# One stretch of 64-row products for each pair of heads, with the maxima turned by VectorE and DMAs, in a gated cross-attention and mixture-of-experts block

## The chip, the cores and the metric

The kernel runs on 1 core of one Trainium2 chip. The metric is the device time of one execution in microseconds, as the median of several runs. The engines are TensorE (PE, its weight loads PEld), VectorE (DVE), ScalarE (ACT), GpSimd (POOL) and SyncE (SP, which here only issues DMAs).

## The reference

```python
x = x + tanh(g_xattn) * attention(layernorm(x), ctx, ctx, wq, wk, wv, mk, mv, wo, biases)
x = x + tanh(g_ffn) * (moe_top2(layernorm(x)) + shared_swiglu(layernorm(x)))
# attention: q = x wq + bq; k = [ctx wk + bk, mk]; v = [ctx wv + bv, mv]
#            softmax(q k^T / 8) v per head, then wo, bo
```

x and ctx are 8 sequences of 256 tokens of width 128; there are 16 heads of width 64; each head sees the 256 keys of its sequence and 128 learned memory keys. The feed-forward part has 8 experts of width 176, two of them per token, scaled by 2.5, and a shared one of width 352. All is in 32-bit floats.

## The kernel before, in words

The tokens go in 4 blocks of 512 (two sequences), each block in 8 pairs of heads: 32 pairs in all. Products that need full precision are made of three products of high and low parts (`fp32r` operands). The stages of a pair `gp` have one letter each, and each engine runs its letters in an order that `turns` sorts out of tables of due times (`PE_TURN`, `ACT_TURN`, `DVE_TURN`, `POOL_TURN`, with exceptions in `FIRST_...`, `LAST_...`, `LATE_...`); an entry (1, t) means: for pair n at time n + t, in units of a pair. Semaphores do the rest.

- Q, K (`project`): q and k of the pair, both heads (128 rows), 3 matmuls each of 128x128 by 512; ScalarE copies the high part out, VectorE the low part (`high`, `low`). V (`values`, L559): values of two heads' groups.
- M (`scores`, L574): 4 units c = 0..3 a pair. A unit has the plain scores of 128 queries against 384 keys, for both heads: two matmuls of 64 rows, one in each half of the array. They serve only for the maximum over the keys (`maximum`, L1056, VectorE, negated).
- N (`shifts`, L585): the maxima, one column for a unit and head in `nmax`, are turned to a row over the queries by TensorE, 4 matmuls with the identity, and ScalarE copies the rows (partitions 0 and 64) to `shift` (`shift_out`, L848).
- S (`scores_t`): 3 products j a pair, keys on the partitions (j = 0 the memory keys, L604; 1 and 2 the others, L614), precise, of 64 rows, both heads in the two halves of the array. Each begins with two matmuls of `top_row` with `shift` (L600), which put minus the maximum under all scores. E (`exps`, L862): ScalarE takes the exponential of each product into `probs`, which has two slots.
- A (`weigh`, L630 and L637): the values' products, in plain 32-bit, both heads in the two column halves of the array, into `bank_o`; T (`out_raw`) copies it out.
- D (`add_keys`, L1331 and L1335): GpSimd adds the three parts of the probabilities; P (`sum_keys`, L651), every second pair, sums over the keys with a column of ones, four products in the four column quarters. R (`invert`, L1067): reciprocals, in 8 pieces for every four pairs; SP broadcasts them over the partitions (`broadcast`, L452, two DMAs of 128 KB a pair); C and B: GpSimd multiplies and takes the low part, H: ScalarE the high part; O (`project_out`, L663), every fourth pair.
- c, x, Z, L, G: turning back of context, input, attention output and second layer norm, and the router's logits, once a block. f...: the feed-forward part, 56 chunks of 9 matmuls (L700, L724).

PSUM has `double[0..2]` of two banks each, `bank_o` and `bank_s`. The score units are in doubles 2, 0, 2, 1 and the products in 0, 1, 0; Q and K take one bank each of double 2, V too. A user of a bank waits for the one before it in TensorE's order (`left`, `take_double`).

TensorE's order in a pair is: product 0, product 1, two score units of the next pair, the values' products, (P), the other two score units, product 2, V, N, Q, (O and the turn-backs), K. SP's order is a loop over the groups of four pairs: four broadcasts, with the loads of the FFN weights between.

## Time and profile before

| | us |
|---|---|
| median of 3 runs | 507.63 (507.61 to 512.73) |
| the profiled execution | 509.5 |
| its span, first to last instruction | 507.6 |
| TensorE busy | 491.7 (97%) |
| VectorE busy | 349.8 (69%) |
| ScalarE busy | 289.2 (57%) |
| GpSimd busy | 355.6 (70%) |

The profile is of one execution; the span is what the rows below cover, and the time of the execution has 1.9 us around it. The first pair's products begin at 24.15 us and the attention's last products end at 370.90 us; from there on the stream is that of the feed-forward part. Matmuls are pipelined, so durations of single matmuls overlap; the chain of waits gives what each group adds.

### The profile page before, as it was taken

The numbers are of one execution on the slowest core, as the hardware profiler recorded it, in microseconds if no ns is written. First come the engines' busy times: TensorE is split into PE (matmuls) and PEld (weight loads), VectorE is DVE, ScalarE is ACT, GpSimd is POOL, SyncE is SP. The second block draws the span as 40 slices with busy tenths as digits, with TensorE's granted clock in tenths as the row PEclk, the third lists the DMA queues.
The fourth block names the chain that finished last, engine by engine and source line by source line (L and its number), as shares of the span: only waits on it lengthen the run. The fifth ranks groups of instructions, "written<-read, shape, count | busy, mean of one in ns | idle before, by whom it ended". The sixth has DMA issues, their size and how long they took to land.

```text
span 507.6 us, 9325 instructions
## 1 busy us (share of the span) xinstructions
PE 491.7 (97%) x3463; PEld 352.9 (70%) x3467; DVE 349.8 (69%) x628; ACT 289.2 (57%) x429; POOL 355.6 (70%) x280
## 2 busy tenths in 40 slices
PE   7899999999999999999999999999999999998997
PEld 5666766667676666767666676767667777787885
DVE  3665668557566765766785577777989769668762
ACT  3454556554673655566465655655676674465553
POOL 3263657794498579749866993984999786865663
PEclk9899999999999999999999999999999999999999
DMA  8600000500320150041007303203700610000000
GB/s 289 174 0 2 2 1 9 77 0 1 52 34 2 13 71 1 1 58 28 1 3 133 93 1 47 37 3 49 113 1 1 77 29 0 1 21 1 1 23 21
DMA packets 19517, 18.66 MB, mean 37 GB/s; under 512 B 3224, under 2 KB 14608, under 8 KB 19472
## 3 DMA queue, kind: packets, MB, share of 16 engines
q1 hardware_dynamic: 18272, 15.95, 18.3%
q10 hardware_dynamic: 1200, 2.12, 1.3%
q8 instruction: 28, 0.46, 0.4%
q14 instruction: 17, 0.14, 0.1%
HBM read 8.62 MB, written 1.05 MB: 19 GB/s over the span
## 4 chain that ended last, share of the span: by engine, by line
PE 80%; DVE 7%; DMA 4%; issue 3%; ACT 3%; POOL 1%; SPq 0%; DVEq 0%; ACTq 0%; POOLq 0%
PE double L700 11%; PE bank_o L637 10%; PE double L546 8%; PE double L614 8%; PE double L574 7%; PE bank_o L630 6%; PE double L559 5%; PE bank_o L724 5%; PE double L600 5%; PE double L604 4%; PE bank_o L663 3%; PE bank_s L651 3%; DMA probs<-in_L_xattn_mk 2%; PE double L585 2%; DMA r_bc<-recip 2%
## 5 line engine op out<-in xcount | busy, mean ns | idle before, releaser
L1056 DVE TENSOR_REDUCE nmax<-double 128x2 fp32r<-128x768 f32 x128 | 116.5, 952 | 60.4 <-PE double L574 60.4
L862 ACT ACTIVATE probs<-double 128x1024 f32<-128x1024 f32 x96 | 95.9, 1025 | 41.8 <-PE double L614 31.9
L1331 POOL TENSOR_TENSOR psum_keys<-probs 128x1024 f32<-128x1024 f32 x32 | 76.3, 2385 | 34.1 <-PE bank_s L651 17.3
L1335 POOL TENSOR_TENSOR psum_keys<-psum_keys,probs 128x1024 f32<-128x1024 f32 x32 | 76.8, 2401 | 21.3 <-ACT probs L862 18.2
L1380 POOL TENSOR_TENSOR qk<-ffn_work,qk 128x512 fp32r<-128x512 f32 x42 | 54.5, 1301 | 25.2 <-ACT qk L937 25.0
L1341 POOL TENSOR_TENSOR o_raw<-o_raw,r_bc 128x512 f32<-128x512 f32 x32 | 41.8, 1315 | 34.5 <-DMA r_bc<-recip 34.4
L637 PE MATMUL bank_o<-probs,v_sb 128*64 128x256 f32 x512 | 60.9, 379 | 0.0
L637 PEld LDWEIGHTS bank_o<-probs,v_sb 128*64 128x64 f32 x512 | 36.7, 137 | 32.1 <-issue 14.0
L869 ACT ACTIVATE o_raw<-bank_o 128x512 f32<-128x512 f32 x32 | 19.1, 598 | 69.1 <-PE bank_o L637 66.6
L614 PEld LDWEIGHTS double<-qk 64*128 64x128 f32 x768 | 54.6, 185 | 4.2
L614 PE MATMUL double<-qk 64*128 64x256 f32 x768 | 56.0, 277 | 0.0
L700 PE MATMUL double<-xT,wqk 128*128 128x512 f32 x192 | 54.1, 398 | 0.5 <-DVE v_sb L1187 0.3
L929 ACT ACTIVATE ffn_work<-double 128x512 f32<-128x512 f32 x56 | 33.2, 594 | 31.0 <-PE double L700 30.7
L574 PE MATMUL double<-qk 64*128 64x384 f32 x256 | 42.3, 389 | 5.1 <-DVE qk L1034 2.8
L1029 DVE SCALAR_TENSOR_TENSOR qk<-double,bq,qk 128x512 fp32r<-128x512 f32 x32 | 24.0, 751 | 33.7 <-ACT qk L838 33.7
L724 PE MATMUL bank_o<-qk,wvs 128*128 128x512 f32 x112 | 43.8, 397 | 0.0
L574 PEld LDWEIGHTS double<-qk 64*128 64x128 f32 x256 | 21.0, 184 | 31.4 <-issue 25.5
L600 PE MATMUL double<-shift,top_row 64*128 64x512 f32 x192 | 41.5, 428 | 1.0 <-issue 0.7
L700 PEld LDWEIGHTS double<-xT,wqk 128*128 128x128 f32 x192 | 35.6, 188 | 9.4 <-DVE v_sb L1187 1.2
L1345 POOL TENSOR_TENSOR oT<-o_raw,oT 128x512 fp32r<-128x512 f32 x32 | 41.4, 1306 | 0.0
L700 PE MATMUL double<-xT,cT 128*128 128x512 f32 x144 | 41.0, 393 | 0.0
L1187 DVE TENSOR_TENSOR ffn_work<-double,ffn_work 128x512 f32<-128x512 f32 x42 | 28.7, 686 | 17.2 <-PE double L700 11.7
(174 smaller groups left out, 895.3 us busy)
## 6 DMA issues: line engine op xcount, KB each, us to landing
r_bc<-recip SPq DMA_DIRECT2D x64, 128.0 KB, 3.8
x_tok<-in_x SPq DMA_DIRECT2D x4, 256.0 KB, 5.4
ffn_work<-in_ctx SPq DMA_DIRECT2D x4, 256.0 KB, 8.4
out<-ffn_work SPq DMA_DIRECT2D x3, 256.0 KB, 2.3
ffn_work<-in_L_ffn_w_gate SPq DMA_DIRECT2D x1, 704.0 KB, 6.0
ffn_work<-in_L_ffn_w_up SPq DMA_DIRECT2D x1, 704.0 KB, 6.6
bv_room<-in_L_ffn_w_down SPq DMA_DIRECT2D x8, 88.0 KB, 3.6
probs<-in_L_xattn_wq_w ACTq DMA_DIRECT2D x1, 512.0 KB, 4.0
```

The lines of the kernel that those rows point to most:

```text
L574: ins = nc.tensor.matmul(bank[:, hh, 0:T], q_of(gp, 0)[rows, c * P:(c + 1) * P], k_high(gp)[rows, at:at + T], start=True, stop=True)
L600: nc.tensor.matmul(bank[:, hh, :], top_row[heads[hh], :], shift[heads[hh], gp % 2, :], start=True, stop=False)
L614: ins = nc.tensor.matmul(bank[:, hh, cols], keys[rows, :], q_of(gp, qs)[rows, cols], start=False, stop=(bb == BB - 1 and k == 2))
L637: ins = nc.tensor.matmul(bank_o[hh * DK:(hh + 1) * DK, cols], v_sb[:, g % 2, 2 * bb + j - 1, at:at + DK], probs[:, slot, j, hh, cols], sta ...
L700: ins = nc.tensor.matmul(bank, gate_up(w, ws, chunk(n)), xT[:, xs, block(n // NJ)], start=(k == 0), stop=(k == 2))
L724: ins = nc.tensor.matmul(bank_d[:, :], wd_parts[wpart][:, chunk(n), :], hid_parts[:, n % RING, hs, :], start=(n % NJ == 0 and k == 0), sto ...
L862: nc.scalar.activation(probs[:, gp % PSLOT, j, :, :], double_of("S", n)[:, :, :], ACT.Exp).then_inc(att["exped"], 1)
L1056: nc.vector.tensor_reduce(nmax[:, gp % 2, c:c + DK + 1:DK], double_of("M", n)[:, :, 0:T], axis=AX.X, op=ALU.max, negate=True).then_inc(att ...
L1331: nc.gpsimd.tensor_tensor(total, at[:, 0], at[:, 1], ALU.add).then_inc(att["summed1"], 1)
L1335: nc.gpsimd.tensor_tensor(total, total, at[:, 2], ALU.add).then_inc(att["summed"], 1)
L1341: nc.gpsimd.tensor_tensor(o, o, r_bc[:, gp % RSLOT, :], ALU.mult).then_inc(att["normed"], 1)
L1380: nc.gpsimd.tensor_tensor(hid_parts[:, n % RING, 1, :], hid[n % RING], hid_parts[:, n % RING, 0, :].bitcast(F32), ALU.subtract).then_inc(f ...
```

## The change

TensorE's order becomes one stretch of 64-row products a pair: score unit 0 of the next pair, product 0, product 1, unit 1, product 2, units 2 and 3; then the values' products, (P), K, (O), Q, V. In five of eight pairs unit 0 is put behind product 0. Units 0, 1 and 2 of a pair all take double 1 and unit 3 takes double 2; the products take doubles 0, 2, 0. V goes to `bank_o`.

The maxima no longer pass TensorE. VectorE writes them to a few spare columns of double 1 in PSUM (`nmax_of`), then makes of them two BF16 parts, a copy and a difference, and turns the small tile with its own 32x32 `transpose` (`turn_maxima`). SP sends the rows with four DMAs (`rows_in`) to partitions 0, 32, 64 and 96 of `shift`, now BF16, where `top_row` has four rows of ones. The products with them come last in product 0 (so that its other six matmuls don't wait) and first in products 1 and 2. ScalarE's copy `shift_out` is gone.

`probs` has one slot in place of two; `o_raw` has eight (two of them in `spare`); the key sums P and K follow the values' products. SP's order comes from a table as well (`SP_TURN`): the rows of each pair (N), the broadcasts (B), and the loads of weights. The FFN's first chunk of products is due ahead of the last pair's products, and TensorE waits there for less (`up`); its accumulators `bank_g` and `bank_u` are laid over doubles 0 and 1 otherwise. Most due times are set anew. The second layer norm's copy for the router gets a turn of its own (J).

```diff
-PSLOT = 2
-OSLOT = 6
+OSLOT = 8
...
-PE_TURN = {"h": [(8 * NBLK, -4.65), (8 * NBLK, -0.69), (8 * NBLK, -0.44), (8 * NBLK, -0.3)], "c": [(8, -4.14)], "w": [(8 * NBLK, -4.035), (8 * NBLK, 0.66)], "b": [(8 * NBLK, -2.02)], "x": [(8, -2.14)],
-           "Q": [(1, -1.26)], "K": [(1, -1.08)], "V": [(1, -1.32)],
-           "M": [(1, -0.82), (1, -0.8), (1, -0.45), (1, -0.43)], "N": [(1, -0.27)],
-           "S": [(1, 0.0), (1, 0.09), (1, 0.59)], "A": [(1, 1.22), (1, 1.3), (1, 1.38)],
-           "P": [(2, 2.47)], "O": [(4, 8.86)], "Z": [(8, 14.86)], "L": [(8, 17.86)], "G": [(8, 18.86)]}
-ACT_TURN = {"t": [(8 * NBLK, -9)], "c": [(8, -4.06)],
+PE_TURN = {"h": [(8 * NBLK, -4.65), (8 * NBLK, -0.69), (8 * NBLK, -0.44), (8 * NBLK, -0.3)], "c": [(8, -4.3)], "w": [(8 * NBLK, -4.035), (8 * NBLK, 0.66)], "b": [(8 * NBLK, -2.02)], "x": [(8, -2.3)],
+           "K": [(1, -1.34)], "Q": [(1, -1.27)], "V": [(1, -1.13)],
+           "M": [(1, -1.0), (1, -0.8), (1, -0.69), (1, -0.67)],
+           "S": [(1, 0.02), (1, 0.11), (1, 0.22)], "A": [(1, 0.36), (1, 0.45), (1, 0.54)],
+           "P": [(2, 2.63)], "O": [(4, 8.7)], "Z": [(8, 14.7)], "L": [(8, 17.7)], "G": [(8, 18.7)]}
...
+SP_TURN = {"N": [(1, -0.44)], "B": [(4, 5.82), (4, 5.83), (4, 6.35), (4, 6.48)]}
...
+            "Q": [(1, -1.2)], "K": [(1, -1.27)], "E": [(1, 0.12), (1, 0.22), (1, 0.34)], "T": [(1, 0.63)],
...
+            "M": [(1, -0.95), (1, -0.76), (1, -0.64), (1, -0.55)], "T": [(1, -0.45)],
...
+             "W": [(1, -1.69)], "D": [(1, 0.34), (1, 0.57)], "C": [(4, 6.2), (4, 6.33), (4, 6.92), (4, 7.05)],
...
+SHORT = [n for n in range(2, PAIRS) if n % NPAIR in (2, 3, 4, 6, 7)]
...
-        probs = sb("probs", [P, PSLOT, 3, 2, BLK])
+        probs = sb("probs", [P, 3, 2, BLK])
+        spare = sb("spare", [P, 2 * HD + D + 2 * P])
         psum_keys = sb("psum_keys", [P, 2, 2, BLK])
         v_sb = sb("v_sb", [P, 2, CH, GW])
-        shift = sb("shift", [P, 2, BLK], F32R)
-        nmax = sb("nmax", [P, 2, DK + CH], F32R)
-        o_raw = sb("o_raw", [P, OSLOT, BLK])
+
+        shift = sb("shift", [P, 2, BLK], BF16)
+
+        nmax_2 = sb("nmax_2", [P, PART], BF16)
+        nmax_t = sb("nmax_t", [P, PART], BF16)
+        o_raw = sb("o_raw", [P, OSLOT - 2, BLK])
...
+        def nmax_of(gp):
+
+
+            return bank_o[:, 0:2 * CH] if gp == 0 else double[1][:, 0, T:T + 2 * CH]
...
-        S_DOUBLE, M_DOUBLE = (0, 1, 0), (2, 0, 2, 1)
-
-
-
-        SINGLE = {"c": 0, "x": 1, "V": 0, "Q": 1, "K": 0, "b": 1, ("V", 0): 1, ("V", 2): 1}
-        FIRST = {("c", 0), ("b", 0), ("x", 0)}
+        S_DOUBLE, M_DOUBLE = (0, 2, 0), (1, 1, 1, 2)
+
+
+
+        SINGLE = {"c": 3, "x": 3, "Z": 3, "L": 3, "G": 3, "O": 3, "V": 6, "Q": 5, "K": 4, "b": 5, ("V", 0): 4, ("V", 1): 5, ("c", 0): 4, ("x", 0): 5}
...
+                def rows_in(gp):
+
+                    after(sp, att["turned"], gp)
+
+                    after(sp, att["scored_t"], 3 * (gp - 2) + 2)
+                    for b in range(P // PART):
+                        row = shift[0:1, gp % 2, b * PART:(b + 1) * PART]
+                        dst = bass.AP(row.tensor, row.offset, [[PART * row.ap[0][0], 4], [P, CH], [1, PART]])
+                        sp.dma_start(dst, nmax_t[b * PART:b * PART + 4 * CH, :]).then_inc(row_in[gp % 2], 16)
...
+                for t, n in turns(SP_TURN, {}, LAST_SP, {}, last=[(20.7, "gu", 0), (PAIRS - 1.8, "wd", 0), (PAIRS - 0.9, "sel", 0)]):
+                    if t == "N": rows_in(n)
+                    if t == "B":
+                        after(sp, att["recip_done"], RECIPS * (n // GRP) + RECIPS - 1)
+                        broadcast(n)
+                    if t == "gu": load_gate_up()
+                    if t == "wd": load_down()
+                    if t == "sel": load_selector()
...
+                        after(pe, att["parted1"], gp - 1)
...
-                def shifts(gp):
-
-                    bank = double_of("M", CH * gp + CH - 1)[:, 0, :]
-                    after(pe, att["maxed"], CH * gp + CH - 1)
-                    if gp == 0:
-                        pe.wait_ge(loads["rows_set"], 2)
-                    for c in range(CH):
-                        ins = nc.tensor.matmul(bank[0:DK + 1, c * P:(c + 1) * P], nmax[:, gp % 2, c:c + DK + 1], ident_r[:, :],
-                                               start=True, stop=True)
-                    ins.then_inc(att["shift_tr"], 1)
-
                 def scores_t(n):
 
                     gp, j = divmod(n, 3)
                     p = gp % NPAIR
                     bank = take_double(pe, "S", n)
                     if j == 0:
-                        after(pe, att["shifted"], gp)
                         after(pe, att["q_lo"], gp)
                         after(pe, att["k_lo"], gp)
                     heads = [slice(hh * DK, (hh + 1) * DK) for hh in range(2)]
-                    for hh in range(2):
-                        nc.tensor.matmul(bank[:, hh, :], top_row[heads[hh], :], shift[heads[hh], gp % 2, :], start=True, stop=False)
+
+                    def less_maxima(start, stop):
+                        for hh in range(2):
+                            ins = nc.tensor.matmul(bank[:, hh, :], top_row[heads[hh], :], shift[heads[hh], gp % 2, :], start=start, stop=stop)
+                        return ins
+
                     if j == 0:
                         for k, (ks, qs) in enumerate(((0, 0), (0, 1), (1, 0))):
                             for hh, rows in enumerate(heads):
-                                ins = nc.tensor.matmul(bank[:, hh, :], mem_k[rows, p, ks, :], q_of(gp, qs)[rows, :],
-                                                       start=False, stop=(k == 2))
+                                nc.tensor.matmul(bank[:, hh, :], mem_k[rows, p, ks, :], q_of(gp, qs)[rows, :],
+                                                 start=(k == 0), stop=False)
+
+                        after(pe, row_in[gp % 2], gp // 2, 16 * P // PART)
+                        if gp == 0:
+                            pe.wait_ge(loads["rows_set"], 4)
+                        ins = less_maxima(False, True)
                     else:
+                        less_maxima(True, False)
...
+                        after(pe, att["exped"], 3 * PAIRS - 4)
+                        pe.wait_ge(mid["gu_lo"], len(SPLIT) - 1)
+                    if n == 1:
+
+                        after(pe, att["exped"], 3 * PAIRS - 2)
+                    if n == NSH + 5:
                         pe.wait_ge(mid["gu_lo"], len(SPLIT))
...
-                def shift_out(gp):
-                    after(act, att["shift_tr"], gp)
-                    after(act, att["scored_t"], 3 * (gp - 2) + 2)
-                    nc.scalar.activation(shift[0:DK + 1, gp % 2, :], double_of("M", CH * gp + CH - 1)[0:DK + 1, 0, :], ACT.Copy).then_inc(att["shifted"], 1)
-
                 def exps(n):
                     gp, j = divmod(n, 3)
                     after(act, att["scored_t"], n)
                     if j == 0:
-                        after(act, att["weighed"], gp - PSLOT)
-                        after(act, att["summed"], gp - PSLOT)
+                        after(act, att["weighed"], gp - 1)
+                        after(act, att["summed1"], gp - 1)
+                    if j == 2:
+                        after(act, att["summed"], gp - 1)
 
                     if gp == 0:
                         act.wait_ge(loads[("wq_lo", "wk_lo", "wv_lo")[j]], 2)
-                    if gp == 1 and j == 0:
-                        act.wait_ge(loads["wo_lo"], 1)
-                        act.wait_ge(loads["mk_tr"], 2)
-                    nc.scalar.activation(probs[:, gp % PSLOT, j, :, :], double_of("S", n)[:, :, :], ACT.Exp).then_inc(att["exped"], 1)
+                    nc.scalar.activation(probs[:, j, :, :], double_of("S", n)[:, :, :], ACT.Exp).then_inc(att["exped"], 1)
...
-                        after(dve, att["shift_tr"], gp - 2)
-                    nc.vector.tensor_reduce(nmax[:, gp % 2, c:c + DK + 1:DK], double_of("M", n)[:, :, 0:T], axis=AX.X, op=ALU.max,
+                        after(dve, att["parted1"], gp - 1)
+                    if n == 0:
+                        after(dve, loads["mk_lo"], 0)
+                    nc.vector.tensor_reduce(nmax_of(gp)[:, c:c + CH + 1:CH], double_of("M", n)[:, :, 0:T], axis=AX.X, op=ALU.max,
                                             negate=True).then_inc(att["maxed"], 1)
+
+                def turn_maxima(gp):
+
+                    whole = nmax_of(gp).rearrange("p (h c) -> p h c", h=2)
+                    part = nmax_2[:, 0:4 * CH].rearrange("p (h k c) -> p h k c", h=2, k=2)
+                    after(dve, att["maxed"], CH * gp + CH - 1)
+                    after(dve, att["turned"], gp - 1)
+                    nc.vector.tensor_copy(part[:, :, 0, :], whole).then_inc(att["parted0"], 1)
+                    after(dve, att["parted0"], gp)
+                    nc.vector.tensor_tensor(part[:, :, 1, :], whole, part[:, :, 0, :], ALU.subtract).then_inc(att["parted1"], 1)
+                    after(dve, att["parted1"], gp)
+
+                    after(dve, row_in[(gp - 1) % 2], (gp - 1) // 2, 16 * P // PART)
+                    nc.vector.transpose(nmax_t[:, :], nmax_2[:, :]).then_inc(att["turned"], 1)
```

## Rows read from the trace of the kernel before

**Rows 1.** The page of the kernel before, parts 1 and 2: busy time, and the granted clock of TensorE

```profile
PE 491.7 (97%) x3463; PEld 352.9 (70%) x3467; DVE 349.8 (69%) x628; ACT 289.2 (57%) x429; POOL 355.6 (70%) x280
...
PEclk9899999999999999999999999999999999999999
```

**Rows 2.** The chain that ended last, around one pair: start us, us, what

```profile
160.50 2.80 PE bank_o L663 x12
...
176.12 0.22 issue
...
179.70 1.00 PE bank_s L651 x8
...
185.33 0.43 PE double L600 x2
185.76 0.69 PE double L604 x6
186.45 0.24 PE double L600 x2
186.69 0.71 PE double L614 x12
187.40 0.61 PE double L574 x4
188.01 1.01 PE bank_o L630 x4
189.02 1.73 PE bank_o L637 x16
190.75 0.55 PE double L574 x4
...
192.24 0.92 PE double L559 x6
193.16 0.35 PE double L585 x4
193.50 1.42 PE double L546 x6
...
205.12 2.80 PE bank_o L663 x12
```

**Rows 3.** The same chain, at the start and behind the attention

```profile
30.17 1.43 PE double L559 x12
...
370.90 3.64 PE double L700 x15
...
375.53 0.90 PE double L700 x3
```

**Rows 4.** The page, part 5: groups of instructions on VectorE, ScalarE and GpSimd

```profile
L1056 DVE TENSOR_REDUCE nmax<-double 128x2 fp32r<-128x768 f32 x128 | 116.5, 952 | 60.4 <-PE double L574 60.4
L862 ACT ACTIVATE probs<-double 128x1024 f32<-128x1024 f32 x96 | 95.9, 1025 | 41.8 <-PE double L614 31.9
L1331 POOL TENSOR_TENSOR psum_keys<-probs 128x1024 f32<-128x1024 f32 x32 | 76.3, 2385 | 34.1 <-PE bank_s L651 17.3
...
L1029 DVE SCALAR_TENSOR_TENSOR qk<-double,bq,qk 128x512 fp32r<-128x512 f32 x32 | 24.0, 751 | 33.7 <-ACT qk L838 33.7
```

**Rows 5.** Small VectorE operations by line: ns min/median/max

```profile
L1121 DVE TENSOR_REDUCE route_work<-bank_o x2: 180/180/181, 230.2 to 320.3; 128x4 f32<-128x32 f32 x2
...
L1212 DVE TENSOR_TENSOR probs<-comb,v_sb x4: 175/420/1207, 368.1 to 466.2; 128x32 f32<-128x32 f32 x4
...
L1214 DVE CAST v_sb<-probs x4: 181/510/2286, 369.4 to 466.4; 128x32 bf16<-128x32 f32 x4
```

**Rows 6.** The page's DMA issues: count, KB each, median us from issue to landing

```profile
r_bc<-recip SPq DMA_DIRECT2D x64, 128.0 KB, 3.8
...
out<-ffn_work SPq DMA_DIRECT2D x2, 128.0 KB, 1.9
```

**Rows 7.** SP's issues by tile: ns min/median/max

```profile
L452 SPq DMA_DIRECT2D r_bc<-recip x64: 544/594/1336, 86.7 to 403.8; - x64
```

More of the change, by code:

```diff
@@ L223, in flamingo_block @@
         parts_blk = flat_v[:, P // 2:P // 2 + BLK // 2].bitcast(BF16)
-        cT_route = flat_p[:, 0:BLK // 2].bitcast(BF16)
-        rest = flat_p[:, BLK // 2:BLK // 2 + CH * E]
+        cT_route = spare[:, HD:HD + BLK // 2].bitcast(BF16)
+        rest = spare[:, HD + BLK // 2:HD + BLK // 2 + CH * E]
         bv_bc = bv_room[:, 0:HD]
@@ L258, in k_low, with o_of @@
             return qk[:, gp % 2, 2 * BLK + KW:]
+        def o_of(gp):
+            slot = gp % OSLOT
+            return o_raw[:, slot, :] if slot < OSLOT - 2 else spare[:, (slot - OSLOT + 2) * BLK:(slot - OSLOT + 3) * BLK]
         def block(blk):
@@ L313, in banks_of @@
                 return (6 + n,)
-            if kind in "QKV" or (kind, n) in FIRST:
-                return (4 + SINGLE.get((kind, n), SINGLE[kind]),)
+            if kind in SINGLE and (kind, n) not in TAIL:
+                return (SINGLE.get((kind, n), SINGLE[kind]),)
             if (kind, n) in TAIL:
                 return (7,)
-            return (6,) if kind != "A" or n % 3 == 0 else ()
+            return (6,) if n % 3 == 0 else ()
         on_bank = [[t for t in pe_turn if t[0] in "QKVMSAcwbxOZLG" and k in banks_of(*t)] for k in range(8)]
         def single_of(kind, n):
-            return (single + [bank_o, bank_s])[banks_of(kind, n)[0] - 4]
+            return (half_double + [bank_o, bank_s])[banks_of(kind, n)[0]]
         def double_of(kind, n):
@@ L500, in held @@
                     for _ in range(HELD[n]):
-                        nc.tensor.matmul(bank_s[:, :], shift[:, 1, 0:P], shift[:, 0, :], start=True, stop=True)
+                        nc.tensor.matmul(bank_s[:, :], shift[:, 1, 0:P], shift[:, 1, :], start=True, stop=True)
                     if n == 0:
```

163 lines of the change are left out of this document (77 added, 86 removed), and 7 rows, old and new, of the table DVE_TURN.

## The prediction

> **What bounds the kernel now.** I read the page first: TensorE is busy 97% of the span at full granted clock; VectorE and GpSimd are near 70%, ScalarE at 57% [rows 1]. A busy TensorE need not be useful, so I next read the chain that ended last, in order of time. The reader is to see two things in it. It stays on TensorE, so a microsecond taken from its stream is a microsecond of the result; and the same operation has different prices in different places [rows 2]. The two products with the shift row cost 0.43 us at 185.33, where 128-row projections came before, and 0.24 us at 186.45, where a 64-row product did. The six values' products cost 0.92 us behind a 64-row product; twelve in a stretch without one cost 1.43 us, 0.72 for six [rows 3]. The three projections behind the key sums cost 0.90 us, while fifteen cost 3.64 us, 0.73 for three, with one change of their own [rows 3]. So each change of the array's shape costs TensorE 0.15 to 0.20 us, and there are many in a pair.
>
> Last I read the groups on the other engines for what the new dependencies must wait for [rows 4 to 7].
>
> **TensorE's work, before.** A pair without extras begins at 185.33 and takes 9.60 us: first scores product with shift 0.43 + 0.69, second 0.24 + 0.71, two score units 0.61, values 1.01 + 1.73, two score units 0.55, third product again like the second (0.93), values' projection 0.92, turned maxima 0.35, projections 1.42 [rows 2]. Key sums add 1.00 to every second pair and the output projection 2.80 to every fourth. Four pairs last 205.12 - 160.50 = 44.62 us [rows 2]; 4 x 9.60 + 2.0 + 2.8 = 43.2, so 1.4 us is left, some 0.5 us of it pauses like the 0.22 us at 176.12, and 0.9 the turning back of blocks, which stays.
>
> **TensorE's work, after.** In one period of the new order stand: first score unit, the three products, the other three score units, values of the pair, key sums, K, Q and V projections.
> - The four score units: 0.55 us for two includes one entry of 0.20, so 0.35 for two, 0.69 for four. The 0.61 at 187.40 has no entry: its second unit goes to the accumulator that the exponential begun near 186.5 reads for 1.03 us [rows 4], to 187.52. That wait of about 0.2 us goes.
> - The three products with the shift: 0.93 + 0.95 + 0.95 = 2.83. The shift row is now four rows of BF16 (two parts for each half) in the same 64-row, 512-column products. I take 0.24 us, as for 32-bit data; between 0.20 and 0.28 it is 0.2 us a pair either way.
> - One entry to 64 rows 0.20, values 2.74 as before (their own entry, about 0.15, is in the 1.01), K projection 0.70 + 0.20 for leaving the 64-column shape (the 0.90 against 0.70 to 0.73 [rows 3]), Q 0.70, V 0.72.
> Sum 8.78 us, where before it was 9.60. The turned maxima (128 matmuls in all) are gone with ScalarE's copy of them.
>
> **New waits inside the stretch.** Clock from the end of V's projection. Score unit 0 ends at 0.37, the first product with its shift runs 0.37 to 1.30, the second to 2.25, unit 1 to 2.42, the third product, which needs the first exponential (1.34 to 2.37), to 3.37. Units 0, 1 and 2 now share one accumulator, so unit 2 waits for unit 1's maximum, 2.46 + 0.95 = 3.41 [rows 4], and ends at 3.62; unit 3 needs the second exponential (3.40), ends at 3.79. That is 0.07 us over the work. Where the first unit is put behind the first product (five pairs of eight) and VectorE takes V ahead of it, unit 1 waits another 0.16. I take 0.2 us: a pair without extras takes 8.98 us. The second product's bank needs Q's difference read out; it starts by the end of V and takes 0.75 [rows 4], over before 1.30. With one buffer for the probabilities the next first exponential waits for GpSimd's first sum: from 3.4 for 2.4 us [rows 4], and its last exponential for the second sum, done about 8.2 against some 12 needed. Covered, unless the work that GpSimd has ahead of them is late by 3 us.
>
> **The new loop, which decides.** The shift is needed only at the end of the first product, 0.9 to 1.1 us into the next period. Unit 3's maximum ends at 5.6 to 5.7, so from the use of one shift to the last maximum is 4.7 us. Then come:
> - VectorE's copy, difference and 32 x 32 transpose. No such operation is in the trace. The nearest are small ones that read PSUM, 0.18 us [rows 5], so 0.6 with the gaps; 0.45 to 3 are the bounds (below).
> - four DMA issues on SP: the next nearest takes 0.59 [rows 7], so the last begins 1.8 us after the first.
> - the landing of 1 KB, not in the trace either. The rows have 1.9 us for 128 KB to the output and 3.8 for each 128 KB broadcast, which come in pairs behind each other [rows 6]. Bounds 1.4 to 3.8; I take 1.9, the nearest to a transfer that has its queue to itself.
> 4.7 + 0.6 + 0.05 + 1.8 + 1.9 = 9.05 us, against 8.98. So the pairs without extras wait about 0.1 us, and those with key sums have 0.9 us to spare. This is close: every 0.1 us more in the loop costs 16 x 0.1 = 1.6 us.
>
> The Trainium skill, "DMA: Bandwidth & Descriptors", section "Anatomy of one DMA", gives a fixed cost of about 2.0 us for a DMA, whatever its size. That speaks against replacing an on-chip turn of 0.35 us of TensorE with four DMAs; by it the loop would be 9.15 and the time 1.6 us worse. No row of this trace has a transfer as small.
>
> **The queues passed.** SP now carries rows and broadcasts in one order. Once in four pairs the third and fourth broadcast, which wait for GpSimd's normalisation, stand ahead of the rows: last broadcast issued near 6.4 of the period, its data landing 3.8 later [rows 6], just where the shift of a pair with key sums is needed (10.9). I charge 0.4 us in four pairs. The 1.4 MB of FFN weights go out once, just behind a pair's rows, with a period to drain: nothing.
>
> **Sum.** Four pairs: 4 x 8.98 + 2.0 + 2.8 + 0.9 + 0.1 = 41.7 us, against 44.62: 2.9, times 8 is 23 us. Off: broadcasts 0.4 x 8 = 3.2; the last pair, whose rows have no projections to hide behind: first FFN products are put there (6 x 0.24), which leaves about 0.6. The start: the last maximum of pair 0 is followed by the loop's 4.3 us in place of 1.0, but the values' projections and the next unit are moved there, and 1.9 us of waiting for maxima behind it goes: 0. FFN, after the attention: TensorE bound, the same products: 0. Total 23 - 3.2 - 0.6 = 19.1 us. The profiled execution took 509.5 us around a span of 507.6, so it would be 490.4; the median of the runs, 507.63, becomes 488.5.
>
> **Rivals.**
> 1. Landing takes as long as the broadcasts' 3.8 us. Loop 10.95: three pairs of four run at it and the one with output projection at 8.98 + 3.8: 45.6 against 44.6, with the turn-backs partly hidden 45.9. Eight times 1.3, and the tail: about 517. At 3.0 us it is 10.15, some 505. For it: [rows 6]; against it: those have a thousand times the bytes and a twin.
> 2. (slower side) The small VectorE steps wait for GpSimd. On this trace a 128 x 32 operation with both inputs in SBUF takes 175 ns at best and 1207 at worst, a cast in SBUF 181 and 2286, but those reading PSUM never vary [rows 5]. The maxima are kept in PSUM, so copy and difference are of the steady kind; the transpose reads and writes SBUF only. It comes near 6.1 of the period, in the middle of GpSimd's two sums (3.4 to 8.2). If it is held to the end of the second, the loop is 11 us, and the time about 515 as in 1. It turns to a loss once it waits over 1.3 us on average. The Trainium skill, "SBUF — State Buffer", section "Who interferes with whom", has such a lock for copies, casts and two-input operations and does not list a transpose. By that rule, this rival falls for an instruction with one SBUF input.
> 3. The changes of shape are not saved: what looks like entry is the wait for data at that place. Then only the turned maxima (0.38) and waits of 0.3 go, with 0.2 of new ones: 32 x 0.48 - 3.8 = 11.5, giving 496. Against it: the 0.20 recurs to 0.01 in each pair, which waits do not.
>
> **How the numbers follow.** Forecast 0.66 (481 to 497: no new waits and no charge for broadcasts at one end, a landing of 2.4 us at the other). Rival 1: 0.13, rival 2: 0.10, rival 3: 0.11. Range 479 to 506, which leaves out most of rival 2 and the long half of rival 1. A measurement of this kernel can tell about 1% from no change. Faster by that: the forecast, rival 3 and a little of rival 1, 0.78. Within it: 0.09. Slower: 0.13.
>
> **What would show it.** In the chain after: no turned maxima, one entry a pair (about 0.2 over the base), values' projection at 0.72 for six, K at 0.90. The period of a pair without extras near 9.0; if it is near 11, the gap stands ahead of the shift's products, released by DMA; then the transpose's longest against its median tells rival 2 from rival 1. What would make me wrong: a landing above 2.4, SP held by a broadcast longer than half a microsecond, or GpSimd's sums becoming late for the single buffer.

## The result: 1.4% slower, and the profile after

The changed kernel takes 516.12 us (median of 4 runs, 515.04 to 516.92) where the kernel before took 508.32 beside it (507.61 to 512.73): ratio 1.0137, interval 1.0082 to 1.0191. The forecast was 488.5, its range 479 to 506: wrong in sign, and 10 us outside. The profiled execution took 516.87 us around a span of 515.1, at a mean granted clock of 0.995.

The page after, parts 1, 2 and 4 (busy time, the granted clock in slices of 12.9 us, and the shares of the chain), answering to [rows 1]:

```profile
PE 481.7 (94%) x3339; PEld 331.3 (64%) x3339; DVE 362.1 (70%) x726; ACT 273.9 (53%) x397; POOL 353.5 (69%) x280
...
PEclk9999999999999999999999999999899999999999
...
PE 55%; DVE 21%; issue 7%; SPq 5%; POOL 4%; ACT 4%; DMA 3%; DVEq 0%; POOLq 0%; ACTq 0%
```

TensorE's busy time fell by 10 us, and yet the span grew by 7.5. The chain says where to look: 21% of it is VectorE, where before it stayed on TensorE for pair after pair [rows 2]. Here is the chain after, around one pair behind an output projection, and then one in which VectorE is nearly in time (start us, us, what; `...` stands for pieces left out):

```profile
160.58 2.79 PE double L691 x12
...
163.40 0.69 DVE x2ln L1121
164.09 0.76 DVE recip L1114 x2
...
164.88 0.08 DVE qk L1060
...
165.48 0.68 DVE v_sb L1078
166.16 0.93 DVE double L1089
...
167.13 0.46 PE double L604 x2
...
167.62 0.98 DVE double L1089
...
168.64 0.62 PE double L604 x4
169.25 1.01 PE bank_o L658 x4
...
194.72 0.70 PE bank_o L587 x6
...
195.54 0.45 PE double L604 x2
195.99 0.70 PE double L626 x6
...
197.85 0.17 PE double L604 x2
...
198.04 0.39 PE double L620 x2
...
199.14 0.55 PE double L604 x4
199.69 1.01 PE bank_o L658 x4
```

In the first pair the chain between 163.4 and 166.2 is VectorE: what it owes from before (x2ln, two reciprocals, Q's difference, V's copy). It is a near tie there: in the timeline unit 0's two matmuls (L604, from 165.55 for 0.52) end within 0.1 us of V's copy. Then come maximum 0, unit 1, maximum 1, units 2 and 3 in turn, and TensorE's products lie in the shade of that. In the second pair, where unit 0 stands first, the chain is nearly all TensorE's. The turned maxima are gone, and so are the changes of array shape inside the stretch: the six values' projections cost 0.70.

The groups of the page, part 5, that answer to [rows 4]:

```profile
L1089 DVE TENSOR_REDUCE double<-double 128x2 f32<-128x768 f32 x124 | 116.6, 963 | 34.0 <-PE double L604 33.6
L887 ACT ACTIVATE probs<-double 128x1024 f32<-128x1024 f32 x96 | 97.4, 1025 | 67.8 <-PE double L620 48.5
L1374 POOL TENSOR_TENSOR psum_keys<-probs 128x1024 f32<-128x1024 f32 x32 | 76.3, 2385 | 60.9 <-PE bank_s L679 45.8
...
L1065 DVE SCALAR_TENSOR_TENSOR qk<-double,bk,qk 128x512 fp32r<-128x512 f32 x32 | 23.6, 737 | 38.1 <-ACT qk L873 38.1
```

None of these became dearer by more than 11 ns. The maxima's idle time fell from 60.4 to 34.0 us: VectorE now often finds its next score unit waiting for it, and not the other way about.

To see which stretch pays, I split each span at the start of the values' products of pair 1 and of pair 29 (pairs counted from 0), first of the kernel before, then of the one after (timeline of TensorE: start us, us, operation):

```profile
46.27 1.08 PE L630 MATMUL bank_o<-probs,mem_v 128*64 128x512 f32 x4
...
356.60 1.08 PE L630 MATMUL bank_o<-probs,mem_v 128*64 128x512 f32 x4
```

```profile
38.61 1.08 PE L658 MATMUL bank_o<-probs,mem_v 128*64 128x512 f32 x4
...
348.75 1.08 PE L658 MATMUL bank_o<-probs,mem_v 128*64 128x512 f32 x4
```

Before: 46.27 to pair 1, 310.33 from pair 1 to pair 29, 151.00 from there to the end of the span. After: 38.61, 310.14, 166.35. TensorE's granted clock is 1.00 in the middle of both, and it is busy 306.6 us of it before and 296.8 after: 9.7 us of its work went, and hardly any time. So 28 pairs in the steady stretch gained 0.2 us, where 17.3 were forecast (seven eighths of 23 - 3.2); the two ends together lost 7.7, where they were to gain 1.9 (the other eighth, less 0.6). The new order reaches its first values' products earlier and so has more left behind pair 29; that alone nets to nothing. The miss is 17.1 us in the middle and 9.6 at the ends.

### The profile page after: what moved, and what is told of

It reads as the page before. It is cut to its first block, busy times and chain, and to the rows that moved or that the text cites. A ratio compares the mean times of both kernels' runs of the same rounds, so it can differ in the third digit from the quotient of the medians.

```text
span 515.1 us, 9397 instructions
## 1 busy us (share of the span) xinstructions
PE 481.7 (94%) x3339; PEld 331.3 (64%) x3339; DVE 362.1 (70%) x726; ACT 273.9 (53%) x397; POOL 353.5 (69%) x280
## 3 DMA queue, kind: packets, MB, share of 16 engines
q1 hardware_dynamic: 20832, 16.08, 17.1%
q10 hardware_dynamic: 1200, 2.12, 1.2%
## 4 chain that ended last, share of the span: by engine, by line
PE 55%; DVE 21%; issue 7%; SPq 5%; POOL 4%; ACT 4%; DMA 3%; DVEq 0%; POOLq 0%; ACTq 0%
PE double L732 9%; DVE double L1089 8%; PE bank_o L665 8%; PE double L604 6%; PE double L574 6%; PE bank_o L756 5%; PE bank_o L658 5%; PE double L691 3%; PE double L642 3%; DMA r_bc<-recip 3%; PE bank_s L679 2%; SPq L479 2%; SPq L469 2%; PE double L620 2%; DVE qk L1065 2%
## 5 line engine op out<-in xcount | busy, mean ns | idle before, releaser
L1089 DVE TENSOR_REDUCE double<-double 128x2 f32<-128x768 f32 x124 | 116.6, 963 | 34.0 <-PE double L604 33.6
L887 ACT ACTIVATE probs<-double 128x1024 f32<-128x1024 f32 x96 | 97.4, 1025 | 67.8 <-PE double L620 48.5
L1374 POOL TENSOR_TENSOR psum_keys<-probs 128x1024 f32<-128x1024 f32 x32 | 76.3, 2385 | 60.9 <-PE bank_s L679 45.8
L642 PE MATMUL double<-qk 64*128 64x256 f32 x768 | 69.2, 311 | 0.0
L604 PE MATMUL double<-qk 64*128 64x384 f32 x256 | 48.2, 409 | 11.4 <-DVE cT L1030 2.8
L642 PEld LDWEIGHTS double<-qk 64*128 64x128 f32 x768 | 56.6, 189 | 1.9
L1384 POOL TENSOR_TENSOR o_raw<-o_raw,r_bc 128x512 f32<-128x512 f32 x24 | 30.6, 1280 | 36.9 <-DMA r_bc<-recip 36.9
L1065 DVE SCALAR_TENSOR_TENSOR qk<-double,bk,qk 128x512 fp32r<-128x512 f32 x32 | 23.6, 737 | 38.1 <-ACT qk L873 38.1
L1232 DVE TENSOR_TENSOR ffn_work<-double,ffn_work 128x512 f32<-128x512 f32 x42 | 28.7, 684 | 30.7 <-ACT ffn_work L960 17.3
L620 PE MATMUL double<-shift,top_row 64*128 64x512 bf16 x192 | 36.2, 387 | 7.8 <-DMA shift<-nmax_t 4.3
L896 ACT ACTIVATE o_raw<-bank_o 128x512 f32<-128x512 f32 x24 | 14.3, 596 | 47.3 <-PE bank_o L665 47.3
L604 PEld LDWEIGHTS double<-qk 64*128 64x128 f32 x256 | 22.5, 185 | 25.2 <-DVE double L1089 14.1
L1114 DVE RECIPROCAL recip<-bank_s 128x64 f32<-128x64 f32 x64 | 30.5, 517 | 7.6 <-PE bank_s L679 7.6
```

The source lines that it names most:

```text
L604: ins = nc.tensor.matmul(bank[:, hh, 0:T], q_of(gp, 0)[rows, c * P:(c + 1) * P], k_high(gp)[rows, at:at + T], start=True, stop=True)
L620: ins = nc.tensor.matmul(bank[:, hh, :], top_row[heads[hh], :], shift[heads[hh], gp % 2, :], start=start, stop=stop)
L642: ins = nc.tensor.matmul(bank[:, hh, cols], keys[rows, :], q_of(gp, qs)[rows, cols], start=False, stop=(bb == BB - 1 and k == 2))
L887: nc.scalar.activation(probs[:, j, :, :], double_of("S", n)[:, :, :], ACT.Exp).then_inc(att["exped"], 1)
L1065: nc.vector.scalar_tensor_tensor(k_low(gp).rearrange("p (b t) -> p b t", b=BB), bank[:, :].rearrange("p (b t) -> p b t", b=BB), bias, src, ...
L1089: nc.vector.tensor_reduce(nmax_of(gp)[:, c:c + CH + 1:CH], double_of("M", n)[:, :, 0:T], axis=AX.X, op=ALU.max, negate=True).then_inc(att[ ...
```

## The experiments

The same three terms for every kernel that ran, from its profiled execution, with the timed ratio to the kernel before, whose median beside them was 507.97 to 508.32. The middle term is 310.14, 309.99, 310.08 and 311.51 us in the four kernels whose middle is the same (after, e1, e9, e6); of e6's 1.4 more, 1.2 lie in pair 20, and the other pairs mostly agree to a few hundredths. A pair's interval is from the values' products of the pair before to its own. The first varies with the granted clock of the first 40 us: 38.61 at 1.00 in the kernel after, 41.67 at 0.91 in e1 and e4, which are the same there. So small effects are read from the middle.

| Kernel | to pair 1 | pair 1 to 29 | to the end | median | ratio, interval |
|---|---|---|---|---|---|
| before | 46.27 | 310.33 | 151.00 | 508.32 | |
| after | 38.61 | 310.14 | 166.35 | 516.12 | 1.0137, 1.0082 to 1.0191 |
| e2, after, no turn | 38.10 | 305.05 | 162.95 | 510.69 | 1.0045, 1.0014 to 1.0076 |
| e5, before, no turn | 46.41 | 303.38 | 151.11 | 502.10 | 0.9882, 0.9816 to 0.9947 |
| e3, after, half maxima | 38.87 | 292.88 | 166.45 | 498.40 | 0.9797, 0.9763 to 0.9830 |
| e12, before, half maxima | 43.81 | 307.45 | 152.24 | 504.33 | 0.9924, 0.9892 to 0.9956 |
| e8, after, both | 36.89 | 290.47 | 164.14 | 493.98 | 0.9716, 0.9678 to 0.9755 |
| e7, after, unit 0 first | 42.21 | 305.28 | 166.31 | 514.20 | 1.0114, 1.0065 to 1.0163 |
| e4, after, router moved | 41.67 | 307.34 | 165.39 | 517.13 | 1.0168, 1.0109 to 1.0226 |
| e1, after, down weights late | 41.67 | 309.99 | 168.24 | 521.26 | 1.0245, 1.0202 to 1.0288 |
| e6, after, tail reordered | 38.63 | 311.51 | 168.96 | 521.97 | 1.0281, 1.0209 to 1.0353 |
| e9, after, tail reordered again | 39.94 | 310.08 | 162.68 | 515.49 | 1.0155, 1.0105 to 1.0205 |
| e10, e9 with e4 and most of e7 | 40.16 | 305.59 | 167.25 | 514.06 | 1.0089, 1.0055 to 1.0122 |
| e11, e10 with half maxima | 37.35 | 296.59 | 163.76 | 501.18 | 0.9881, 0.9819 to 0.9944 |

### Is it the row of the maxima (the turn and its DMAs)?

**e2_no_turn** takes turn_maxima and rows_in out, and the waits on them.

```diff
-                        after(pe, row_in[gp % 2], gp // 2, 16 * P // PART)
-                    nc.vector.tensor_copy(part[:, :, 0, :], whole)...
-                    nc.vector.tensor_tensor(part[:, :, 1, :], whole, part[:, :, 0, :], ALU.subtract)...
-                    nc.vector.transpose(nmax_t[:, :], nmax_2[:, :]).then_inc(att["turned"], 1)
-                        sp.dma_start(dst, nmax_t[b * PART:b * PART + 4 * CH, :])...
```

> The changed kernel without the turn: VectorE's copy, difference and transpose and SP's row DMAs are left out, the shift stays zero, so nothing is subtracted ahead of the exponentials; all else, the maxima too, is kept. Theory A (the loop through VectorE and DMAs is not what holds a pair; the maxima in a shared accumulator and extra work on VectorE are): the tail's 5 us and some 0.3 us of VectorE in half of the pairs go, 505 to 508. Rival C (the loop's latency holds the pairs, as the first rival of the prediction had it): 16 pairs or more gain over 0.8 us, so 495 or less.

510.69 us, still slower than before, and outside what either theory said. In its profiled execution, the fastest of its ten, the middle is 5.1 us shorter and the end 3.4. Of the 5.1, pairs 20 and 28 give 1.56 and 0.95, which go without touching the turn as well (e4, below); pairs 7, 11 and 27 give 2.5, and the others keep their interval to a few hundredths. With halved maxima on both sides (e3 and e8, below) the turn's share of the middle is 2.4 us, 2.2 of it in the same three pairs. So the new loop holds some 2.5 us of the middle, at most the 5.1, and 3.4 at the tail, and not the 17: rival C falls.

Its parts came out as forecast. The transpose, by tile in the kernel after (count, ns min/median/max), then SP's issues of the rows:

```profile
L1104 DVE STREAM_TRANSPOSE nmax_t<-nmax x32: 211/211/214, 21.8 to 362.1; 128x32 bf16<-128x32 bf16 x32
```

```profile
L479 SPq DMA_DIRECT2D shift<-nmax_t x128: 520/521/1192, 22.1 to 367.2; - x128
```

Copy and difference are 0.17 us each, the transpose 0.21 and never held; the last of four issues begins 1.79 us after the first (365.37 to 367.16 at the last pair), and TensorE goes on at 368.98, 1.8 us after it. Rivals 1 and 2 fall in the form in which I gave them. The Trainium skill, "DMA: Bandwidth & Descriptors", section "Anatomy of one DMA", has about 2.0 us fixed, and has it for the DMAs of GpSimd's path; these are SP's, and the trace shows 1.8. The Trainium skill, "SBUF — State Buffer", section "Who interferes with whom", does not have an operation with at most one input in SBUF wait for GpSimd, outside the modes that use two ports; the trace agrees, with 211 to 214 ns in all 32 transposes.

**e5_before_no_turn** takes the turned maxima out of the kernel before.

```diff
-                    for c in range(CH):
-                        ins = nc.tensor.matmul(bank[0:DK + 1, c * P:(c + 1) * P], nmax[:, gp % 2, c:c + DK + 1], ident_r[:, :], ...)
-                    nc.scalar.activation(shift[0:DK + 1, gp % 2, :], ..., ACT.Copy).then_inc(att["shifted"], 1)
```

> The kernel before without its turn of the maxima on TensorE (128 matmuls) and ScalarE's copy; the shift stays zero, nothing is subtracted ahead of the exponentials. By the prediction's price of 0.38 us a pair it takes 507.6 - 12 = 495.5. Rival: TensorE only gets to wait for VectorE's maxima instead, and it takes over 502.

502.10 us, where I expected 495.5, and just on the rival's side of 502: the middle falls by 6.95 us, 0.25 a pair on average and not 0.38. The average hides three kinds of pairs. In 20 of the 28 the interval falls by 0.30 to 0.51 us, about the price. In six (2, 6, 7, 9, 10 and 23) it falls by 0.02 to 0.14, and the chain of e5 shows why, here in pair 9 (L559 is V's projection, L1038 VectorE's copy of it):

```profile
125.18 0.93 PE double L559 x6
...
126.14 0.70 DVE v_sb L1038
...
126.89 0.96 PE double L546 x3
```

One of the next projections needs the accumulator that VectorE is still reading, and the turned maxima stood in just that gap (0.34 us at 127.73 in the chain before): there the saving was cover. In pairs 20 and 25 the interval grows, by 0.55 and 0.86 us, and V's projection waits 0.9 us each for VectorE's maxima, as the rival had it.

### Is it the chain of maxima?

**e3_half_max** takes each maximum over 192 of its 384 columns; the arithmetic around it is the same.

```diff
-nc.vector.tensor_reduce(nmax_of(gp)[:, c:c + CH + 1:CH], double_of("M", n)[:, :, 0:T], ...
+nc.vector.tensor_reduce(nmax_of(gp)[:, c:c + CH + 1:CH], double_of("M", n)[:, :, 0:T // 2], ...
```

> The changed kernel with each maximum taken over the first 192 of the 384 scores only (the subtracted value is then not the true maximum); all instructions stay, VectorE's 128 reductions take about 0.55 us in place of 0.96. Theory A (from Q's difference on, the stretch is a chain on VectorE: V's copy, maximum 0, unit 1, maximum 1, unit 2): every period shrinks, by 0.2 us where nothing else stands ahead of the maxima and by 0.5 to 0.8 us with the output projection or a turn-back; the time falls by 10 to 16 us. Rival (TensorE's own work is longer than I summed): under 4 us.

**e12_before_half** is the same edit on the kernel before.

> The kernel before with the maxima over half of the scores. Theory A (before the change the maxima lay beside other work of TensorE, after it they are in its path): it gains under 3 us, where the changed kernel gained 17. Rival (the maxima held TensorE before as well): over 8 us.

**e8_no_turn_half_max** is e2 and e3 together.

> The changed kernel without the turn (shift stays zero) and with the maxima over half of the scores: what is left is TensorE's own stream in the new order. My sum of its work says 8.78 us for a pair without extras. Theory A: such a pair takes 8.8 to 9.0 us. Rival (the changes of shape aren't saved by having one stretch): 9.2 or more, as with the full maxima (9.3).

This is the answer. e3 takes 498.40 us, 17.7 below the kernel after, more than the 10 to 16 expected and nearly all of it in the middle (17.26). e12 takes 504.33, 3.9 below its own, 2.88 in the middle (about 0.1 in most pairs): a little more than theory A's 3 by the median, and far from the rival's 8. The reductions themselves, from the groups of e3 and then of e12, shrank alike, from 0.96 to 0.56 us:

```profile
L1089 DVE TENSOR_REDUCE double<-double 128x2 f32<-128x384 f32 x124 | 67.0, 563 | 41.2 <-PE double L604 41.1
```

```profile
L1056 DVE TENSOR_REDUCE nmax<-double 128x2 fp32r<-128x384 f32 x128 | 65.5, 554 | 83.0 <-PE double L574 82.9
```

112 maxima of the middle times 0.40 us are 44.8 us of VectorE. After the change 17.26 / 44.8 = 39% of it comes out as time; before, 2.88 / 44.8 = 6%. Of the 17.26, 2.5 lie in pairs 20 and 28, which e4 (below) gives back with whole maxima; without them, and by e8 against e2 (14.58), it is 33%. The same work was beside TensorE's and is now in its path.

The pairs fall into two kinds, and not by their extras, as I had expected. Where unit 0 stands behind product 0 (18 of the 28 intervals), halving gives 0.59 to 0.78 us, with key sums and output projection (0.64 to 0.72) as without (0.68). Where unit 0 stands first it gives 0.19 to 0.34, but for pairs 20 and 28. The chain of the kernel after, in pair 2, of the first kind:

```profile
45.13 0.93 DVE double L1089
...
46.09 0.46 PE double L604 x2
...
46.58 0.98 DVE double L1089
...
47.60 0.62 PE double L604 x4
48.21 1.01 PE bank_o L658 x4
```

Maxima 0 and 1 are both on the chain. In pair 16, of the second kind and shown above from 194.72, it stays on TensorE, and only the last two units are held (0.55 us at 199.14, where e3 has 0.35).

e3 also tests my sum of TensorE's work, since it leaves every matmul. Its chain in the same pair 2:

```profile
43.97 0.91 PE double L626 x6
44.88 0.23 PE double L620 x2
45.11 0.17 PE double L604 x2
45.28 0.23 PE double L620 x2
45.52 0.71 PE double L642 x12
46.23 0.17 PE double L604 x2
46.40 0.23 PE double L620 x2
46.63 0.71 PE double L642 x12
47.34 0.45 PE double L604 x4
47.79 1.01 PE bank_o L658 x4
```

Nothing waits, and the interval is 8.85 us against my 8.78 (8.83 to 8.85 in pairs 1, 2 and 10, which have no extras). Where unit 0 stands first (pairs 8, 16 and 24) it is 9.08 or 9.09, in e8 too, also in a chain that never leaves TensorE, with 0.12 us of waiting ahead of unit 0; the rest of these 0.24 us I did not trace. Its middle, 292.88, is 17.4 below the kernel before, as was forecast for whole maxima (17.3); that is in part chance, since 2.4 us of the turn are still in it. With halved maxima on both sides (e12) the new order gains 14.6, and e8, with no turn, 17.0 against e12, which has its own. The work was saved. The maxima took it.

**e7_no_short** puts unit 0 ahead of the first product, and its maximum ahead of V's copy, in every pair.

```diff
-SHORT = [n for n in range(2, PAIRS) if n % NPAIR in (2, 3, 4, 6, 7)]
+SHORT = []
```

> The changed kernel without the exception for five pairs of eight: unit 0 stands ahead of product 0 in every pair, and VectorE takes maximum 0 ahead of V's copy. Theory A: in those pairs unit 1 starts up to 0.6 us earlier, but where V's copy now ends last the values' products may wait; between -6 and 0 us in all.

The middle falls by 4.86 us, half of it in pairs 20 and 28 as in e2 (2.5), though the median of its two runs barely shows it: 514.20, with the first 40 us at a clock of 0.87 in the profiled one. Pairs without extras go from 9.53 to 9.31 and those with key sums and output projection from 13.29 to 13.08; pairs 18 and 26, where unit 0 now waits 1.15 us for ScalarE's copy of the second layer norm (L920), go from 10.24 to 10.85 and 10.77. The 0.22 us are near the 0.16 that I gave to unit 1 for V's copy. The pair stays at 9.3: halving the maxima in this order (e11, below) takes it to 9.10, and the rest is in TensorE's own chain (9.08 in e8).

### What VectorE owes at that moment

**e4_route_even** moves five of the router's six steps by one or two periods.

```diff
-"H": [(8, 18.77), (8, 19.58), (8, 19.59), (8, 19.61), (8, 20.58), (8, 20.59)]
+"H": [(8, 18.77), (8, 20.56), (8, 20.57), (8, 20.58), (8, 22.58), (8, 22.59)]
```

> The changed kernel with the router's later steps on VectorE moved from an odd period, where GpSimd is in its sums, to even ones, where VectorE waits for the key sums. Theory A (a two-input operation on 128 x 32 is held 2.3 us by GpSimd and pushes Q, K and the maxima back): the two blocks concerned lose 1.5 to 2 us each, the time falls by 3 to 4 us, to 512 to 513. Rival D (it is moved to another place where it is held as long): within 1 us.

Pair 20 falls from 11.60 to 10.03 us and pair 28 from 10.23 to 9.30, the middle by 2.80; the median, 517.13, does not fall to the 512 to 513 expected (clock 0.91 in the first 40 us). What had held pair 20, in the timelines of VectorE and of GpSimd after:

```profile
237.33 2.33 DVE L1175 TENSOR_TENSOR route_work<-route_work 128x32 f32<-128x32 f32 x1
...
237.22 2.39 POOL L1374 TENSOR_TENSOR psum_keys<-probs 128x1024 f32<-128x1024 f32 x1
```

In e4 the same line takes 191 to 193 ns each time. An operation with both inputs in SBUF was held to the end of GpSimd's, as the Trainium skill, "SBUF — State Buffer", section "Who interferes with whom", has it, and [rows 5] had warned of it at 1.2 us. It isn't new work, but now K's difference and the maxima stand behind it: rival 2's mechanism with another instruction, for 2.8 us of the middle in all, where rival 2 had the whole kernel some 26 us above the forecast.

### The hand-over to the last part

SP is one queue, and at the end it holds broadcasts, the down weights, the last rows and the selector. After the change the last rows stand behind ten loads of down weights (358.14 to 365.3). TensorE's stretch around it (windows: PE, PEld, DVE, ACT, POOL busy, granted clock, DMA share):

```profile
360.00:380.00 20.00, 15.66 (x103) 8.81 (x102) 9.12 (x23) 9.61 (x16) 13.77 (x10) 0.91 0.44 79
```

**e1_down_late** issues the down weights behind the last rows (and sets two broadcasts anew, which stay behind them).

```diff
-(20.7, "gu", 0), (PAIRS - 1.8, "wd", 0)
+(20.7, "gu", 0), (PAIRS - 1.43, "wd", 0)
```

> The changed kernel with one thing moved: SP issues the ten loads of the down weights behind the last pair's four row DMAs, not ahead of them. Theory A (SP's order holds the last pair): the last shift lands about 5 us earlier, TensorE's 2.5 us gap and the stretched products before it go, and the time falls by 4 to 6 us, to 510 to 512. Rival B (the tail is held by VectorE and GpSimd anyway): under 1.5 us.

521.26 us, 5 slower, where neither theory had a loss. The last pair's interval falls as expected (12.46 to 9.05 us), and then TensorE stands for 6.6 us (waits of TensorE in e1, 355 to 400 us; total, times, longest):

```profile
PE bank_o L665 <- ACT probs L887: 6.6, 1, 6.6
```

The last exponential is behind ScalarE's copy of the selector, whose DMA was now behind the down weights and broadcasts.

**e6_tail** puts rows, selector, down weights (as in e1) in this order on SP, and ScalarE's copy behind the last exponential.

```diff
-LAST_SP = {("B", PAIRS - 6): PAIRS - 1.4, ("B", PAIRS - 5): PAIRS - 1.39}
+LAST_SP = {("B", PAIRS - 6): PAIRS - 1.425, ("B", PAIRS - 5): PAIRS - 1.42}
-(PAIRS - 0.9, "sel", 0)]):
+(PAIRS - 1.435, "sel", 0)]):
-[(F0 + 0.1, "sel", 0)]
+[(F0 + 0.2, "sel", 0)]
```

> The changed kernel with the last pairs' order mended in three places: SP issues the last row DMAs, then the selector, then the down weights, and ScalarE copies the selector behind the last exponential, not ahead of it. The attention before is untouched. Theory A (the tail's loss is SP's order, twice: once through the last shift, once through the selector that ScalarE's last exponential stands behind): the pauses of TensorE at the last pair go, with the lower granted clock behind them; 506 to 510. Rival B: the late broadcasts behind the down weights cost as much again, and it stays above 513.

521.97 us, on rival B's side of 513. Now the broadcasts behind the down weights come late; GpSimd waits for them, ScalarE for GpSimd, TensorE for ScalarE. Its longest wait, and its chain there:

```profile
PE double L732 <- ACT ffn_work L960: 6.4, 1, 6.4
```

```profile
373.94 4.07 DMA r_bc<-recip
...
378.15 1.26 POOL o_raw L1384
```

**e9_tail_2** has the broadcasts first, then rows, selector, down weights; the rest is as in e6.

```diff
-LAST_SP = {("B", PAIRS - 6): PAIRS - 1.4, ("B", PAIRS - 5): PAIRS - 1.39}
+LAST_SP = {("B", PAIRS - 6): PAIRS - 1.46, ("B", PAIRS - 5): PAIRS - 1.45}
```

> The order of the last pairs mended otherwise: on SP the third and fourth broadcast of the last group but one stand ahead of the last rows, then rows, selector, down weights; ScalarE copies the selector behind the last exponential. In the mend before it those broadcasts stood last, GpSimd's normalisation waited for them and with it ScalarE's order. Theory A: TensorE has no pause over 2 us after the last shift, no stretch of lower clock behind it, 506 to 510. Rival: the queue only has a new last, and it stays at 514 or more.

No wait of TensorE above 2.0 us is left, the granted clock between 360 and 380 is 1.00, and the end term is 3.7 us better than after, yet the median is 515.49, and not the 506 to 510 expected: the timed runs hardly show it. The chain now goes through GpSimd from 379 to 390 us (differences at 1.2 to 1.3 us, oT at 2.8 for two) before it comes back to TensorE. So SP's order mattered, and each order only chose who waits; what GpSimd owes at the hand-over is the next bound. How much of the 9.6 us is whose I did not separate: 3.4 goes with the row (e2). Another 3.3 lie behind the last pair's values' products: from there to the end it is 139.5 us before (from 368.09), and 142.8 after (from 372.31) and in e2. Whose these are stays open.

**e10_mended** puts e9, e4 and e7 (SHORT kept in one pair of eight, two reciprocals moved) together, and **e11_mended_half** adds the half maxima.

```diff
-if n % NPAIR in (2, 3, 4, 6, 7)]
+if n % NPAIR == 2]
-"R": [(4, 4.6), (4, 4.62), (4, 4.64), (4, 4.81), (4, 4.82), (4, 5.6)
+"R": [(4, 4.6), (4, 4.62), (4, 4.64), (4, 4.77), (4, 5.58), (4, 5.6)
```

> As the one before, and in the attention: the router's later steps in even periods, unit 0 ahead of product 0 in all but the pairs n with n mod 8 = 2, one reciprocal piece each out of the way of the output's second half and of Q's difference. By the pairs' lengths of the earlier runs: -5 us by the units' order, -2.5 by the router's steps, -1 by the reciprocals, on top of the tail: 498 to 503. If under 500 it is better than both kernels. Rival (the clock at the start and after pauses takes back what is won): 505 or more.

> As the one before, with the maxima over the first half of the scores only (the softmax stays the same in exact arithmetic, the shift is only a smaller number). TensorE's own stream then sets the attention: 8.84 us for a pair without extras; 486 to 491, near what was predicted for the changed kernel. Rival: 495 or more, if the tail is held by something else.

Both came out above what I expected. e10 takes 514.06 us: the middle keeps e7's gain (305.59), which had held most of e4's already, and adds nothing to it, and the kernel is still slower than before, by 0.5 to 1.2%; whether the clock took the rest, as its rival has it, was not tested. e11 takes 501.18, and its middle of 296.59 is worse than e3's 292.88: with short maxima, having unit 0 first is no gain. Against e10 the halving gives 9.00 us of the middle, 20% of the 44.8, where it gave 33 to 39% in the kernel after: unit 0 first takes a maximum off the path. No version of the changed kernel with whole maxima beat the kernel before.

## Why the prediction was wrong

- **TensorE's work, after: right.** 8.78 us a pair against 8.83 to 8.85 where unit 0 stands behind product 0 and nothing waits (e3), though 9.08 where it stands first. The changes of shape were real and were saved, so rival 3 falls. (The Trainium skill, "TensorEngine Tiling (Array Packing)", section "Key Properties", says that changing the tiling mode drains TensorE; the trace agrees, at 0.15 to 0.20 us.) The turned maxima cost near their price of 0.38 in 20 of 28 pairs and gave 0.25 on average (e5), since they covered a copy in some.
- **New waits inside the stretch: this step failed.** I gave 0.07 to 0.2 us a pair. Full against half maxima is 0.59 to 0.78 us more where unit 0 stands behind product 0 and 0.19 to 0.34 elsewhere, 14.8 / 28 = 0.53 on average without pairs 20 and 28's 2.5; and that is a floor, since half maxima may still hold some pairs.

  The mechanism was in my working (unit 2 waits for unit 1's maximum), and its size was wrong. I took a unit as 0.17 us of TensorE's stream, when what VectorE waits for is its result: in the chain after, unit 1 starts at 167.13 and its maximum at 167.62, so unit and maximum are 1.50 us and not 1.12. The last two units, which wait for that maximum, then cost 0.62 and not 0.38. From the start of unit 1 to the values' products I had 2.25 to 3.79, 1.54 us; in pair 2 it is 46.09 to 48.21, 2.12. (The Trainium skill, "TensorE: Matmul & The Clock Gate", section "Single matmul latency", gives (398 + N) / 2.4 ns for one bf16 matmul on the full array by itself; an estimate from it for 384 columns is 0.33 us, and the trace shows 0.46 for a unit of two. I had not used it.)

  What VectorE owes at the stretch's start is Q's difference, 0.75, and V's copy, 0.68. I had counted the first for its bank alone and the second with 0.16, and in most pairs it costs little: maximum 0 starts within 0.2 us of unit 0's end, and within 0.1 at 45.08 and at 166.12. It costs where more stands there: in pair 5's interval (12.00 us) three reciprocals lie between, product 1 waits 1.2 us for Q's difference, and maximum 0 starts at 77.63, 1.5 us after its unit; and in pairs 20 and 28 (e4). I had priced none of that.

  No run gave units 0, 1 and 2 accumulators of their own, so how much of the loss is the length of a maximum and how much the one accumulator that makes unit 2 wait for it was not separated.
- **The new loop: right in its parts.** 0.6, 1.8 and 1.8 us for small steps, issues and landing (forecast 0.6, 1.8, 1.9). I called it what decides, and the other chain decided. It holds some 2.5 us of the middle, against 2.8 charged for seven groups.
- **GpSimd's first sum: wrong, and without price.** It waits for the key sums in 13 periods, 45.8 us in all (the page's L1374, above), and not from 3.4 of the period. TensorE's waits don't name it.
- **The last pair, 0.6 us: wrong.** The rows' wait at the end is 3.4 us (e2) and the ends missed by 9.6 together. The 1.4 MB of gate and up weights that I priced at nothing cost nothing: they go out at 250.96 to 253.5 us, and pairs 21 and 22 take 13.33 and 10.05 us, as pairs 17 and 14 do without them (13.32, 10.06). What I had not priced at all is the ten loads of down weights, which stand ahead of the last rows.
- **FFN, 0: right for most of it.** TensorE's wait at 420.69 us before and at 427.92 after is the same place; from there to its last products it is 83.1 and 83.3 us. The 3.3 us of the hand-over lie ahead of it.
- **Two slips that move nothing.** 23 - 3.2 - 0.6 is 19.2 and not 19.1, and the broadcasts have 128 times the bytes of a row's DMA and not a thousand times.

## What to carry to other kernels

Before work is packed into one dense stretch, walk the other engine through it as well: list what it owes at the stretch's start, and count producer, consumer and buffer as a loop, with the producer's full time to result and not its time in the stream. An engine at 69% busy with its operations spread out can be the bound once two of them must take turns with the other engine. A cheap test is to halve the suspected operation in both orders and to compare what share of it comes out as time, here 6% against 33 to 39%; and to compare it pair by pair, since an average hid here which pairs pay.

## What the runs showed of the hardware

- A unit of two 64-row matmuls of 384 columns takes 0.17 us in TensorE's stream, and the VectorE operation that waits for it starts 0.49 us after it starts.
- In these runs a lower granted clock of TensorE follows where it has stood longest. In 360 to 380 us it is 1.00 before, in e2 and in e9, where the longest wait around it is 1.2 us (e2) and 2.0 us (e9), and 0.91 after, where the longest is 2.5 us. Around e6's 6.4 us it reads 0.82 between 380 and 400:

```profile
380.00:400.00 20.00, 18.64 (x71) 12.50 (x73) 14.82 (x24) 11.41 (x20) 19.86 (x15) 0.82 0.01 2
```

  A wait there costs more than its length: the four matmuls of L658 behind it take 1.63 us at 372.31 in the kernel after, and 1.08 elsewhere. The first 40 us read 0.91 to 1.00 among kernels that are the same there, and pair 1 came at 38.61 to 41.67 us: enough to bury an edit worth 3 us.
- A 1 KB transfer between places in SBUF, issued by SP, costs 0.52 us of SP's queue, and from the start of its issue until its reader starts it is 1.8 us (367.16 to 368.98, the last pair).
